# Placing scattered rows group by group among the shared experts, and the second projection's inverse root moved from GpSimd to ScalarE and VectorE

### What does this kernel compute?

```python
x = x + attn_a(layernorm(x))        # 16 heads of 16
x = x + ffn(layernorm(x))
x = x + attn_b(layernorm(x))
x = x + ffn(layernorm(x))

def ffn(x):                         # n = 2048 tokens, E = 64 experts, K = 4, F = 64
    logits = flat @ router_w
    scores = softmax(logits)
    _, topk_idx = top_k(logits + router_bias, K)
    topk_scores = take_along_axis(scores, topk_idx)
    topk_scores = topk_scores / topk_scores.sum(-1)
    comb = zeros((n, E)).at[arange(n)[:, None], topk_idx].set(topk_scores)
    routed = sum over e of comb[:, e] * ((silu(flat @ wg[e]) * (flat @ wu[e])) @ wd[e])
    shared = (silu(flat @ swg) * (flat @ swu)) @ swd        # width 512
    return routed + shared
```

### What was edited?

In the routing stage VectorE normalises the first four tiles and GpSimd the other twelve. The matrix products that count ranks now also give the counts after each group, and a new function place(g) gives places to the rows of group g right after its own ranks: an expert whose rows outgrow its first tile is given further tiles as they come. The matrix products and gates of the shared experts are issued between the groups, from the first group on, in an order written out by hand; ranks are read from the accumulator directly and are no longer copied by ScalarE. In the second projection ScalarE takes the square root and VectorE the reciprocal, in place of a power on GpSimd; VectorE's work on the previous batch's split is issued ahead of the normalisation of the next one. Loops over batches in these parts are unrolled. `pick(g)` is the body of the former loop over groups without the copy to `eidx`.

```diff
@@ -424,7 +429,7 @@
                     pool.wait_ge(cast_done.sem, 1)
                     pool.wait_ge(hot_in.sem, 16 * 6)
                 else:
-                    pool.wait_ge(brstd_ready.sem, B)
+                    pool.wait_ge(*g_used(0, NT * K))
                 mark_heads(0)
                 mark_heads(1)
...
                 rsqrt_variance(r, 2 - r)
-                for i in range(NT):
-                    if i == 0 or i == TB:
-                        pool.wait_ge(*rstd_ready(r, 2 * (2 - r) - 1 + (i > 0)))
+                pool.wait_ge(*rstd_ready(r, 2 * (2 - r)))
+                for i in range(GT, NT):
                     pool.tensor_scalar(xn_all[:, i, :], X[:, i, :], mv[:, i, 0:1], rstd[:, i:i + 1],
-                                       ALU.subtract, ALU.mult).then_inc(rn_ready.sem, 1)
+                                       ALU.subtract, ALU.mult).then_inc(rp_ready.sem, 1)
 
 
                 pool.wait_ge(zeroed.sem, 16 * B)
-                pool.wait_ge(*rn_ready(r, NT))
+                pool.wait_ge(*rn_ready(r, GT))
+                pool.wait_ge(*rp_ready(r, NT - GT))
                 for i in range(NT):
...
-                def batch_rstd(b):
-                    pool.wait_ge(bve_ready.sem, b + 1)
-                    pool.tensor_tensor(brstd[:, :], bve[:, :], mhalf[:, 0:TB], ALU.pow).then_inc(brstd_ready.sem, 1)
                 for b in range(B):
...
                                                 ).then_inc(g_in[n % GRING].sem, 16)
-                    if r == 0 and b:
-                        batch_rstd(b - 1)
-                if r == 0:
-                    batch_rstd(B - 1)
 
...
                 def turn_normal(b):
-                    pe.wait_ge(*rn_ready(r, b * TB + TB))
-                    pe.wait_ge(*xnt_ready(r, b - 1))
+                    if b < 2:
+                        pe.wait_ge(*rn_ready(r, b * TB + TB))
+                    else:
+                        pe.wait_ge(*rp_ready(r, b * TB + TB - GT))
+                    pe.wait_ge(*xnt_ready(r, b))
                     for tt in range(TB):
                         for c in range(KC):
-                            mm = pe.transpose(ps[6 + b % 2][:, c * S + tt * P:c * S + tt * P + P],
+                            mm = pe.transpose(ps[7][:, c * S + tt * P:c * S + tt * P + P],
...
                 def ranks(g):
                     pe.wait_ge(*msk_ready(r, g + 1))
-                    pe.wait_ge(*cum_ready(r, g))
+                    pe.wait_ge(*cum_ready(r, g + 1))
                     pe.wait_ge(*rank_out(r, g))
                     for a in range(GT):
-                        at = ps[3][:, a * E:(a + 1) * E]
+                        at = ps[6][:, a * E:(a + 1) * E]
                         pe.matmul(at, ltri, msk[g % 2][:, a * E:(a + 1) * E], start=True, stop=False)
                         for earlier in range(a):
                             pe.matmul(at, onesb, msk[g % 2][:, earlier * E:(earlier + 1) * E], start=False, stop=False)
-                        mm = pe.matmul(at, onesb, cum[g % 2], start=False, stop=True)
-                    mm.then_inc(rank_done.sem, 1)
+                        pe.matmul(at, onesb, cum[g % 2], start=False, stop=True)
+                    pe.matmul(ps[6][:, GT * E:GT * E + E], onesb, cum[(g + 1) % 2], start=True, stop=True).then_inc(rank_done.sem, 1)
...
+                turn_normal(2)
+                turn_normal(3)
+                for s in range(B + 1):
+                    if s < B:
+                        shared_in(s, 0)
+                    if s >= 1:
+                        shared_out(s - 1)
+                    if s in (1, 2):
+                        turn_normal(2 * s + 2)
+                        turn_normal(2 * s + 3)
+                    if s < B:
+                        shared_in(s, 1)
+                    if s in (0, 1, 2, 4):
+                        ranks(min(s, 3))
+                    if s < 3:
+                        logits(s + 1)
+                    if s == 5:
                         pe.wait_ge(*tef_ready(r, 1))
...
+                        pe.transpose(ps[6][0:1, 3 * P:4 * P], tef, ident[:, :]).then_inc(teT_done.sem, 1)
...
                 def project_step(s, i, has):
                     last = 2 - r
+                    if has[0] and r == 1:
+                        act.wait_ge(bve_ready.sem, s + 1)
+                        act.activation(bsd[:, :], bve[:, :], ACT.Sqrt).then_inc(bsd_ready.sem, 1)
+                    if has[last] and r == 1:
+                        second_part(s - 1, 1 - i)
                     if has[0]:
...
+                for b in range(4):
+                    keep_turned(b)
+                exponents(0)
+                for s in range(B):
+                    shared_tanh(s, 0)
+                    if s in (1, 2):
+                        keep_turned(2 * s + 2)
+                        keep_turned(2 * s + 3)
+                    if s in (1, 2, 4):
+                        exponents(min(s, 3))
...
+            def batch_normalise(b):
+
+                dve.wait_ge(*xT_done(1, b))
+                dve.wait_ge(bsd_ready.sem, b + 1)
+                dve.reciprocal(brstd[:, :], bsd[:, :]).then_inc(brstd_ready.sem, 1)
                 dve.wait_ge(brstd_ready.sem, b + 1)
                 settle()
                 for tt in range(TB):
-                    dve.tensor_scalar(xn[:, tt, :], X[:, bass.ds(b * TB + tt, 1), :].rearrange("p a d -> p (a d)"),
-                                      bmv[:, tt, 0:1], brstd[:, tt:tt + 1], ALU.subtract, ALU.mult).then_inc(xn_ready.sem, 1)
+                    dve.tensor_scalar(xn[:, tt, :], X[:, b * TB + tt, :], bmv[:, tt, 0:1], brstd[:, tt:tt + 1],
+                                      ALU.subtract, ALU.mult).then_inc(xn_ready.sem, 1)
+
+            def split_rest(b):
+
+                dve.wait_ge(*p1_ready(1, b + 1))
+                dve.wait_ge(*p2_ready(1, b))
+                dve.wait_ge(*p3_ready(1, b))
+                dve.tensor_tensor(res, qr[b % 2], pt[b % 2][:, 0, :], ALU.subtract).then_inc(res_ready.sem, 1)
+
+            def split_last(b):
+
+                dve.wait_ge(*p2_ready(1, b + 1))
+                dve.tensor_tensor(pt[b % 2][:, 2, :], res, pt[b % 2][:, 1, :], ALU.subtract).then_inc(p3_ready.sem, 1)
...
+                if r == 0:
+                    pipeline(dve, B, 2, 2, project_step)
+                else:
+                    for b in range(B + 1):
+                        if b < B:
+                            combine(0, b, b % 2)
+                            batch_norm(b)
+                        if b >= 1:
+                            split_rest(b - 1)
+                        if b < B:
+                            batch_normalise(b)
+                            add_bias(b)
+                        if b >= 1:
+                            split_last(b - 1)
...
+                def place(g):
+
+                    now, was = tiles[g % 2], tiles[(g + 1) % 2]
+                    end = ends[g % 2]
+                    over = lambda table: table.rearrange("p (a e) -> p a e", a=1).broadcast_to([P, GT, E])
+                    rank = ps[6][:, 0:GT * E].rearrange("p (i e) -> p i e", i=GT)
+                    dve.wait_ge(*rank_done(r, g + 1))
+                    link(dve.tensor_scalar(cnt_i, ps[6][:, GT * E:GT * E + E], float(P - 1), None, ALU.add))
+                    dve.tensor_tensor(far, rank, over(limit), ALU.is_ge)
+                    link(dve.tensor_single_scalar(cnt_i, cnt_i, 7, ALU.arith_shift_right))
+                    dve.tensor_tensor(slotmap, rank, over(old_at), ALU.add).then_inc(rank_out.sem, 1)
+                    link(dve.tensor_copy(ntf, cnt_i))
+                    link(dve.tensor_scalar(now, ntf, -1.0, 0.0, ALU.add, ALU.max))
+                    link(dve.tensor_tensor(grown, now, was, ALU.subtract))
+                    link(dve.tensor_tensor_scan(end, one64, grown, 0.0 if g == 0 else ends[(g + 1) % 2][:, E - 1:E], ALU.mult, ALU.add))
+                    link(dve.tensor_tensor(new_at, end, now, ALU.subtract))
+                    link(dve.tensor_scalar(new_at, new_at, float(P), float((E - 1) * P), ALU.mult, ALU.add))
+                    link(dve.tensor_tensor(moved, new_at, old_at, ALU.subtract))
+                    link(dve.tensor_tensor(far, far, over(moved), ALU.mult))
+                    dve.wait_ge(*rank_out(r, g + 1))
+                    link(dve.tensor_tensor(slotmap, slotmap, far, ALU.add))
+                    for a in range(GT):
+                        ins = dve.tensor_tensor(prod[:, a * 256:(a + 1) * 256].rearrange("p (k e) -> p k e", k=K), oh[:, g * GT + a, :, :],
+                                                slotmap[:, a:a + 1, :].broadcast_to([P, K, E]), ALU.mult)
                     link(ins)
                     link(dve.tensor_reduce(slotf, prod.rearrange("p (a e) -> p a e", e=E), AX.X, ALU.add))
...
+                    dve.tensor_copy(slot[:, 4 * g:4 * g + 4, :].rearrange("p i k -> p (i k)"), slotf).then_inc(slot_ready.sem, 1)
```

(161 more changed lines are left out.)

113 lines of the change are left out of this document (34 added, 79 removed).

### Where does the old version spend its time?

How to read it: one execution, slowest core, us unless ns; L and a number is a source line. 1 busy time by engine, 2 the same in 40 slices (tenths; PEclk the granted TensorE clock), 3 DMA queues, 4 the chain that set the end, 5 groups by cost and what they waited for, 6 DMA issues and landing times.

```text
span 1232.1 us, 23970 instructions
## 1 busy us (share of the span) xinstructions
PE 924.1 (75%) x7700; PEld 705.7 (57%) x7700; DVE 701.2 (57%) x1839; ACT 448.6 (36%) x955; POOL 505.2 (41%) x566
## 2 busy tenths in 40 slices
PE   3985899976399988895557599996759997889000
PEld 2764677746288766683445345545648876777000
DVE  4777777735945433353467689943975543445333
ACT  2552555542011244452233168871201144455000
POOL 3000422216477422233785343214377632232676
PEclk9997999986699998998677679997679998999555
DMA  6284899949842489873387367705242359995343
GB/s 228 56 171 81 167 218 217 258 103 243 185 141 102 140 254 267 256 242 119 100 190 193 64 98 108 104 1 144 61 138 102 123 181 238 274 273 186 120 131 115
DMA packets 159010, 196.99 MB, mean 160 GB/s; under 512 B 17328, under 2 KB 137648, under 8 KB 155824
## 3 DMA queue, kind: packets, MB, share of 16 engines
q1 hardware_dynamic: 99744, 94.56, 35.4%
q0 software_dynamic: 22848, 68.18, 17.2%
q10 hardware_dynamic: 36304, 32.84, 9.1%
HBM read 132.86 MB, written 90.18 MB: 181 GB/s over the span
## 4 chain that ended last, share of the span: by engine, by line
PE 24%; DVE 8%; DMA 6%; POOL 5%; issue 3%; SPq 2%; ACT 2%; ACTq 2%; DVEq 0%; POOLq 0%
PE ps L783 4%; POOL big L522 4%; PE ps L823 4%; PE ps L633 3%; DMA yd<-tmp 3%; PE ps L602 3%; DMA big<-yd,slot 2%; PE ps L618 2%; PE ps L794 2%; PE ps L835 2%; PE ps L806 1%; ACTq L310 1%; PE ps L710 1%; SPq L342 1%; SPq L350 1%
## 5 line engine op out<-in xcount | busy, mean ns | idle before, releaser
L853 ACT ACTIVATE tmp<-ps 128x256 f32<-128x256 f32 (+1 forms) x328 | 145.3, 472 | 125.5 <-PE ps L806 32.0
L940 ACT ACTIVATE tmp<-ps 128x384 f32<-128x384 f32 (+1 forms) x256 | 135.7, 544 | 72.4 <-PE ps L621 46.5
L480 POOL DMA_INDIRECT xd<-big,slot x128 | 126.4, 987 | 83.3 <-DVE slot L1334 44.9
L522 POOL DMA_INDIRECT big<-yd,slot x128 | 131.1, 1024 | 42.0 <-issue 25.5
L448 POOL COPY arena<-negmax 24x2048 bf16<-24x2048 bf16 x32 | 60.6, 1893 | 175.7 <-ACT negmax L853 175.7
L602 PE MATMUL ps<-arena 96*128 96x256 bf16 (+1 forms) x512 | 105.8, 278 | 13.2 <-DVEq L285 10.6
L618 PE MATMUL ps<-arena 120*128 120x256 bf16 (+1 forms) x512 | 100.8, 264 | 0.9 <-POOL arena L448 0.3
L1391 DVE SCALAR_TENSOR_TENSOR tmp<-tmp,ps 128x128 f32<-128x128 f32 x128 | 36.8, 287 | 104.0 <-ACT tmp L1009 103.3
L1078 DVE SCALAR_TENSOR_TENSOR X<-big,comb,X 128x256 f32<-128x256 f32 (+1 forms) x128 | 57.9, 481 | 66.7 <-DMA big<-yd,slot 66.7
L1401 DVE COPY tmp<-ps 128x256 f32<-128x256 f32 x128 | 53.7, 424 | 68.6 <-PE ps L835 37.5
L1184 DVE TENSOR_REDUCE tmp<-ps 128x2 f32<-128x512 f32 x128 | 81.6, 683 | 7.8 <-PE ps L602 7.8
(11 more groups left out here) (168 smaller groups left out, 1917.4 us busy)
## 6 DMA issues: line engine op xcount, KB each, us to landing
big<-xd POOLq DMA_DIRECT2D x128, 256.0 KB, 4.7
arena<-parts SPq DMA_DIRECT2D x192, 128.0 KB, 5.6
xd<-zero SPq DMA_DIRECT2D x8, 2048.0 KB, 14.1
spill<-in_we SPq DMA_DIRECT2D x128, 128.0 KB, 3.2
yd<-tmp POOLq DMA_DIRECT2D x64, 256.0 KB, 3.2
yd<-tmp ACTq DMA_DIRECT2D x64, 256.0 KB, 3.5
parts<-arena SPq DMA_DIRECT2D x128, 96.0 KB
arena<-in_we SPq DMA_DIRECT2D x8, 1024.0 KB, 9.2
```

The source lines that it names most:

```text
L480: pool.indirect_dma_start(xd[:, :], bass.IndirectOffsetOnAxis(ap=slot[:, i, k:k + 1], axis=0), xn_all[:, i, :], None).then_inc(scattered.s ...
L522: pool.indirect_dma_start(gring[n % GRING], None, yd[:, :], bass.IndirectOffsetOnAxis(ap=slot[:, b * TB + m % TB, m // TB:m // TB + 1], ax ...
L853: return act.activation(dst, src, ACT.Copy)
L940: act.activation(prob[h % 8][:, 0:n], ps[2 + h % 2][:, 0:n], ACT.Exp).then_inc(exp_ready.sem, 1)
```

### What were the times without the change?

| | value |
|---|---|
| median of 3 runs | 1237.13 us (1236.69 to 1238.62) |
| profiled execution's own time | 1233.89 us |
| its span in the profile | 1232.1 us |
| PE busy | 924.1 us (75%) |
| DVE busy | 701.2 us (57%) |
| POOL busy | 505.2 us (41%) |
| ACT busy | 448.6 us (36%) |
| mean granted TensorE clock | 0.862 of full |

### What was predicted before the run?

It took GpSimd's scatter and TensorE's shared experts to bind each routing stage. From 1237 us it took 40 for both rounds' routing, added 3 for waits, took 4 for the second projection: 1196 us, range 1180 to 1215.

### Did it help?

Change in run time: -4.1%.

The changed kernel takes 1186.86 us, the median of 4 runs (1184.3 to 1189.74), against 1237.88 us for the kernel before, measured beside it. The ratio is 0.9589 with a 95% interval of 0.9547 to 0.9632: 51 us faster.

The account below looks back on a forecast made before the run.

Parts of the forecast that it names:

- two long strands: Routing stage: GpSimd's scatter and TensorE's shared experts bind; starting both earlier starts the expert stage about 20 us sooner per round.
- The start and end of the scatter: GpSimd, first round: scatter starts near 307 us and, if groups keep ahead, ends near 390.
- price of the new placing: Routing stage, first round: pick and ranks done by 298 us, the first places 7 us later.
- later groups come before they are wanted: Routing stage: the scatter ends near 390 us if groups of places keep ahead of its 20 us each.
- The end of the shared experts: First round: TensorE's shared work, from 290 us, ends near 395; VectorE's last gates and sum near 398.
- waits in the fixed order: Routing stages: waits in the hand-written order take some 2 to 4 us off the 40 us gained in both rounds.
- What ends the stage: Routing stage, first round: scatter ends near 390 us, TensorE's shared work near 395, VectorE's last gates and sum near 398.
- The second projection: Second projection: 4 us gained, within 0 to 10, from the removed power wait and GpSimd no longer held between gathers.
- VectorE no longer waits for GpSimd's power: Second projection: VectorE's wait for the power, 3.4 us in one batch, goes.
- closes a loop through the projection: Second projection: split ahead of each normalisation puts its latency into the loop; in the slower case 2 us a batch, 16 us.
- The casts still collide: Second projection: VectorE's last normalisation, 7.3 us beside GpSimd's casts, may still collide with them.
- The expert stages were taken as unchanged: Expert stages, both rounds: the forecast sum has no term for their length, only for their earlier start.

### Why was the prediction right, and which of its terms were off?

The forecast was 1196 us with a range of 1180 to 1215; 1186.86 us was measured. Its main argument was that a routing stage has two long strands, a scatter of 64 transfers on GpSimd and the shared experts on TensorE, and that the change starts both earlier, so that the expert stage behind them starts about 20 us sooner in each round.

**The main cause, shown.** The routing stages are 24.3 and 24.0 us shorter, because the scatter and the shared experts both start early: the first scatter 30.1 us after GpSimd's root of the variance in place of 46.0, and the shared experts 12.2 us after it and without the long wait, where before they flowed only from 63.0. It takes both. With places given out group by group but the shared experts left behind the fourth group, the last scatter was issued 107 us after that root (128 before the change), and yet the expert stage started at 151 us (144 before) and the kernel took 1243.5 us (1240.8 before the change, measured beside it). With the changed kernel's scatter held back by 16 to 18 us and nothing else moved, the expert stage moved by 15 to 17.5 us in each round and the kernel took 1214.0 us. That kernel has the shared experts early and the scatter about where it was before the change, and its stages are 6.8 and 8.7 us shorter than before: so much the early shared experts give alone. With a quarter of the scatter left out it moved by only 1 us. With the changed routing and the old second projection the kernel took 1190.2 us: nearly the whole gain. The routing was changed in more ways than these two: VectorE's normalisation of the first tiles lets TensorE begin the router's products 6.1 us after the root in place of 10.0, and what this gives by itself was not tried.

**The start and end of the scatter: right.** The forecast walked through the traced durations and had the first scatter near 307 us and the last near 390; they were 307.04 us and 390.9. It needed the price of the new placing, about 7 us (measured 6.7, from 299.3 to 306.0 us), and a check that later groups come before they are wanted: they did, 7 to 12 us ahead of the first transfers that used them.

**The end of the shared experts: right in kind, too late by 3 us.** It had TensorE's end near 395 us and VectorE's near 398 us; they were 392.3 and 395.0 us, in a stage that itself began 1.2 us later. And it took off another 2 to 4 us for waits in the fixed order. TensorE does wait in the changed stage, 0.5 to 2.8 us at a time, but the end was early all the same, so nothing was to be taken off. So 37 us were counted for both rounds and 48 came: this is the term that was sized too small, by 11 us, more than the whole miss of 9, as the expert stages took 5 back.

**What ends the stage: not quite as said.** The forecast had the shared experts last, with the scatter done 8 us before them. In the changed kernel TensorE waits 3.9 us at the end, and what it waits for is the first load of scattered rows, issued 2.1 us after the last scatter; the expert stage starts at 396.2 us, 1.2 us after VectorE's last sum. The two strands end together, and the scatter by a hair last.

**The clock.** The granted clock of the first 46 us of the stage rose from 0.61 to 0.85, as TensorE was busy for 39.3 us of them in place of 30.1. The Trainium skill, page "TensorE: Matmul & The Clock Gate", section "What's actually happening", says that the throttled clock is the default state and activity releases it; this trace agrees, with 16 products of the router's logits of the same shape taking 3.67 us right after a wait, at a granted clock of 0.50 (1.2 GHz), and 1.98 us in the stream, at 1.00 (2.4 GHz). How much of the shorter stage is the clock's was not separated.

**The second projection: 4 us forecast, 3 to 9 measured.** With that part alone changed the kernel took 1231.9 us, a ratio of 0.9938 (0.9901 to 0.9974), so 3 to 12 us, with 7 between the medians; on top of the changed routing it made 1186.9 of 1190.2 us. In the traces this part of the kernel is 3.9 us shorter with it alone, 6.8 from the kernel before to the changed one, and 8.7 on top of the changed routing. Two things were said of it. That VectorE no longer waits for GpSimd's power, with which each batch's layer norm was taken: yes. Before, the first batches waited 6.7, 6.4 and 3.4 us, since the power stood on GpSimd's queue behind the next gathers; after, the root costs 1.7 us in the first batch, 1.28 of it a table load of ScalarE, and next to nothing later. In the first four batches the lead grew to 8 us (a batch's normalisation 49.0 us after the first gather, 57.3 before). And that the split of the previous batch, put ahead of each normalisation, closes a loop through the projection: the trace shows it. Ahead of the second, third, sixth and seventh normalisations the split waited 2.0, 1.3, 3.9 and 3.3 us on VectorE for parts that ScalarE writes, and the normalisation had to wait with it; before, the split's only such wait among these batches, 2.4 us, stood behind the normalisation. The sixth came 15.0 us after the fifth (12.5 before), with ScalarE itself held there for 3.8 us by a store of earlier parts. The fifth came 16.0 us after the fourth (12.8 before), but there VectorE waited 6.7 us in all for gathered rows, not for the split. What the loop costs in the end, beside the gathers and stores, was not tried.

**The casts still collide, as said.** GpSimd's two casts of the head marks, 3.6 us each, ran under the last batch's normalisation before the change and stretched it from 0.74 to 7.27 us. They start earlier now, right after the last sum, and hit two instructions: one on two columns took 2.25 us in place of 0.17, and the normalisation 3.70. That is 5 us more than usual for both, against 6.5 before, so the collision costs almost as much as it did. The Trainium skill, page "SBUF — State Buffer", section "Who interferes with whom", says that VectorE's copies, casts and tensor_scalar in a mode with two ports share a port pair with GpSimd, and that the second to start blocks until the first is done. The trace agrees: the instruction stretched to 2.25 us ends at 656.7 us, when the first cast, begun at 653.08 us, has had its 3.6 us.

**The expert stages were taken as unchanged; they were 5 us longer in the two profiles.** They took 158.7 and 154.4 us against 154.7 and 153.4 before. In the traces of the other kernels run here such stages took 149 to 156 us, with the old and the new routing alike. So the change does not make them longer by itself, and spread between executions is likely; but 158.7 lies above all of the others, there is one trace of each kernel, and a cause was not found.

The sum closes: 24.3 + 24.0 + 6.8 - 4.1 - 0.9, and -0.7 in the attentions and the last gathers, make the 49.4 us between the two spans.

### What carries over to other kernels?

Where a stage ends when the later of two strands ends, ask for each what it waits for at its start, and cost a change that starts only one of them at the small slack between them. Here the scatter had been about 10 us ahead (an estimate: its last transfer ended at 404.3 us, the first load and its rows took 5.3 us more in the changed kernel, and the stage started at 419.3 us). Early shared experts alone gave 7 and 9 us, early places alone gave nothing (the stage grew by 7 us), and both together 24 us a round. Walking a new order by durations of rows, engine by engine, came within 4 us on a stage of 120 us, and here the extra 2 to 4 us set aside for waits were not needed. When a strand is handed out in parts, each part is needed only when the one before has been issued, so the feeding engine can do other work in between, as VectorE does here with the gates of the shared experts.

### What did the runs show of the hardware that was not expected?

A GpSimd instruction can stretch even a very small VectorE instruction by its whole rest: 0.17 to 2.25 us for one on two columns. The shared experts' pace of 10.36 us a batch is so tight that one sum of 0.68 us, placed behind 2.0 us of gates instead of ahead of them, makes it 11.95 us and the kernel 24 us slower (1267.95 against 1243.47 us).
